# Convolution result stored with its two column parities side by side, and placed in pairs

## The chip, the cores and the metric

The kernel runs on all 8 cores of one Trainium2 chip, one launch. The batch of 16 images is split, two images to a core; the cores exchange nothing. The metric is the device time of the slowest core in microseconds. Engines are named as in the profile: PE (TensorE, matmuls), DVE (VectorE), ACT (ScalarE), POOL (GpSimd), and SP (SyncE), whose queue issues almost all DMAs.

## The reference, cut to what matters

The input `x` is (16, 64, 192, 192) in float32.

```python
xn = group_norm(x, 32 groups)                    # eps 1e-5
F_att, F_idt = xn[:, :16], xn[:, 16:]
k = (gelu(mean(F_att) @ w1.T + b1) @ w2.T + b2)  # per image and channel: a 3x3 filter
out = conv13x13(F_att, lk_filter) + depthwise3x3(F_att, k)
y = concat([out, F_idt], axis=channels)
return x + einsum('bchw,oc->bohw', y, fusion_w) + fusion_b
```

So 16 of the 64 channels go through a dense 13x13 convolution, to which an image's own 3x3 filter is added; then a 64x64 matrix mixes all channels in every pixel, and the input is added.

## The kernel before, in words

**Tiles and stages.** An image has 6 stages of 32 rows, so a core has 12 (S = 12, `s` = 0 to 11). A stage makes 8 blocks of 4 rows by 192 columns, called units; four units are a pixel tile of 16 rows. A pixel tile is one of R = 10 slots of `xr`: partitions 0 to 95 hold the 48 unconvolved channels (loaded by SP, two groups of rows), partitions 96 to 127 the 16 convolved channels of the same pixels. A slot is filled, fused, evacuated in place and stored, and then loaded again.

**The convolution.** PE computes it in blocks of 4 rows by 2 columns: the partitions of a result are 2 column positions x 4 rows x 16 channels, in four groups `g` of 32 partitions. In rows and in columns the even and odd parts are combined so that nine products of matmuls (k = 0 to 8, line 1096, 24 matmuls each in fp16, high and low parts) give the four results of row-block parity `q` and column parity `e`. DVE adds the products up (`add_product`, line 874): products 1 and 2 give `ab`, products 3 and 4 give both parities `e` of `y` for q = 0 and 1 (384 elements), products 5 to 8 are added into one parity each (192 elements, in place). Product 0 is copied out by ACT first (`share`, line 622).

**The copies around the change.** The four results of a stage are in `y`. The pixel tile wants, in each row, column `4n + 2*(g//2) + e`; so ACT's `place(s, q)` copies `y` into the tile's partitions 96 to 127 in eight instructions (two `e`, four `g`, line 643), each 32 partitions x 192 elements, written to every fourth word. In the last stage DVE takes ten of the sixteen copies (`place_rest`, line 883).

**Fusion.** `fuse` (line 1151) multiplies a unit's 128 partitions x 384 pixels by the channel matrix `wx` (fp32) into one of two PSUM banks; ACT evacuates it with the bias into the tile in place (line 631); DVE adds the input of the convolved channels (`add_rest`, line 893, in the last stage line 905), and SP stores the tile. The units of a stage are fused during the next stages, between the products of PE (after k >= 2; 8 or 12 units in a stage); the last stage's eight come at the end. A unit waits for the `place` of its row-block parity.

**Other work.** ACT also normalises the rows of the stage after next (line 592), takes its odd columns (605) and makes the fp16 high parts (`split_high`, lines 612 and 613). POOL makes differences of rows and columns (490 to 498) and the low parts (518). DVE takes the statistics of the pixel tiles of an image (line 753, twelve tiles); from them come, by a chain of small steps over PE, DVE and ACT (lines 821 to 844, square root at 664, PE at 1070 to 1078), `wx` and the bias. This chain stands in stage 2 for image 0 and in stage 8 for image 1; PE waits for it between products. It needs all twelve tiles of an image, four of which are loaded ahead of their turn into slots that just came free.

**Order.** Each engine's list is written out by hand, and all run in order. The list of ACT at the border of two stages is: `place(s-1, 0)` after the last product but one, `split_high(s+1)`, `place(s-1, 1)`, `share(s)`, then evacuations, normalising (k = 3, 4), odd columns (k = 5). DVE's `add_product` 3 and 4 wait until `y` was copied out in the stage before. SP runs through loads and stores in order; a tile's store waits for `add_rest`, a load for the store of the tile that was in its slot.

Of the kernel before, what the change touches and what calls it, by code (L numbers as in the profile page):

```python
# [24 lines left out]
ACT = mybir.ActivationFunctionType  # L25
# [19 lines left out]
NR = 4  # L45
# [3 lines left out]
S = B * T  # L49
NP = NR * NW  # L50
# [5 lines left out]
TA = TROWS // PH  # L56
# [3 lines left out]
TPS = ROWS // TROWS  # L60
# [6 lines left out]
XIDT = 2 * IDT  # L67
# [46 lines left out]
def pair_done(s, k):  # L114

    return NK * s + 1 + max(i for i, other in enumerate(product_order(s)) if other // PAIR == k // PAIR)


def fusions(s):

    first = sum(FUSE_STEP[p % T] for p in range(1, s))
    after = [[] for _ in range(NK)]
    n = FUSE_STEP[s % T] if s else 0
    k0 = FUSE_FIRST if s % T == 2 else FUSE_LATER

    k1 = NK if s < S - 1 else NK - 2
    for i in range(n):
        after[k0 + i * (k1 - k0) // n].append(divmod(first + i, NQ))
    return after
# [13 lines left out]
def load_of(i):  # L143

    return LOADS.index((i // TILES, i % TILES, False))
# [15 lines left out]
def build(nc, x, wbase, lkflat, consts, tap, out):  # L161
    with ExitStack() as ctx:
        def sb(name, shape, dt=F32):
            return ctx.enter_context(nc.sbuf_tensor(name, shape, dt))
# [4 lines left out]
        def sem(name):  # L169
            return ctx.enter_context(nc.semaphore(name))  # L170


        xr = sb("xr", [128, R, PIX])
# [16 lines left out]
        eab = edge[:, 3 * 4 * 256:3 * 6 * 256].rearrange("p (e b n) -> p e b n", e=3, b=2)  # L190
        s22 = sb("s22", [128, NP])
        ab = sb("ab", [128, 2, NP])
        y = sb("y", [128, 2, 2, NP])
        rest = sb("rest", [128, 2, PIX])
        cst = sb("cst", [128, NCONST])
        lk_all = sb("lk_all", [128, ATT * ATT * LK * LK // 128])
# [103 lines left out]
        post = sem("post")  # L300
        placed = sem("placed")
        placed_rest = sem("placed_rest")
# [9 lines left out]
        def product(k):  # L312
            return conv[:, k // PAIR, k % PAIR * NP:k % PAIR * NP + NP]
# [52 lines left out]
        def fused(g):  # L366
            return fus[:, bank_of(g), 0:HALF] if bank_of(g) < FUS_BANKS else conv[:, 0, 0:HALF]

        def place_at(s, q, e, g):

            n = load_of(TPS * s) % R
            tiles = xr[XIDT:128, n:n + TPS, :].rearrange("p s (a l n o) -> p s a l n o", a=TA, l=2, o=4)
            return (tiles[:, :, q:TA:2, g % 2, :, 2 * (g // 2) + e],
                    y[32 * g:32 * g + 32, e, q, :].rearrange("p (s a n) -> p s a n", s=TPS, a=TA // 2))

        def wait_tiles(eng, s):
            n = load_of(TPS * s)
            for m in range(n, n + TPS):
                eng.wait_ge(x_loaded[m % R], load_count(m))

        def of_vector(s, q, e, g):
            return s == S - 1 and (e == 0 or q == 1 and g % 2 == 1)

        @block.sync
        def _(sp):
# [186 lines left out]
        def _(act):  # L572
# [61 lines left out]
            def place(s, q):  # L634

                act.wait_ge(post, 8 * s + 6 + 2 * q)
                wait_tiles(act, s)
                for e in range(2):
                    for g in range(4):

                        if not of_vector(s, q, e, g):
                            dst, src = place_at(s, q, e, g)
                            last = nc.scalar.activation(dst, src, ACT.Copy)  # L643
                last.then_inc(placed, 1)

            def mids_high_of(b, j):
# [83 lines left out]
        def _(dve):  # L730
# [79 lines left out]
            def mids_low_of(b, j):  # L810
                dve.wait_ge(mids_high, 3 * b + mids_order(b).index(j) + 1)
                if j == JAB:
                    low_of(w_lo[:, JAB, :, 0, :, :], w_hi[:, JAB, :, 0, :, :], wab[:, :, :, :], mids_low)
                else:
                    tap_at = 1 if j == JA else 0
                    low_of(w_lo[:, j, :, 0, tap_at, :], w_hi[:, j, :, 0, tap_at, :], wf[:, :, 2 if j == JA else 1, :], mids_low)
# [39 lines left out]
            def add_product(s, k):  # L856

                dve.wait_ge(conv_done, pair_done(s, k))
                if k in (1, 2):
                    dve.wait_ge(shared_out, s + 1)  # L860
                    dst, src, in0 = ab[:, k - 1, :], s22[:, :], product(k)
                elif k in (3, 4):
                    dve.wait_ge(post, 8 * s + 2)
                    if s >= 1:

                        dve.wait_ge(placed, 2 * (s - 1) + k - 2)
                    dst, src = y[:, :, k - 3, :], ab[:, :, :]
                    in0 = product(k).rearrange("p (o n) -> p o n", o=1).to_broadcast([128, 2, NP])
                else:
                    e, q = (k - 5) % 2, (k - 5) // 2  # L870
                    dve.wait_ge(post, 8 * s + 3 + q)
                    dst = src = y[:, e, q, :]
                    in0 = product(k)
                nc.vector.scalar_tensor_tensor(out=dst, in0=in0, scalar=cscale[:, 0:1], in1=src, op0=ALU.mult, op1=ALU.add).then_inc(post, 1)  # L874

            def place_rest(q, e):

                dve.wait_ge(post, 8 * (S - 1) + 5 + 2 * q + e)
                wait_tiles(dve, S - 1)
                for g in range(4):  # L880
                    if of_vector(S - 1, q, e, g):
                        dst, src = place_at(S - 1, q, e, g)
                        last = nc.vector.tensor_copy(dst, src)
                if q == e:

                    last.then_inc(placed_rest, 1)

            def add_rest(i):

# [86 lines left out]
            for s in range(S):  # L976
                image, t = divmod(s, T)
                after = fusions(s)
                for k in range(NK):
                    if k == 0:  # L980
                        if t == 0 and image:
                            mids_low_of(image, JB)
                        if s == T - 3:
                            att_dev_of(1)
                    if k == 1:
                        if t == 2:
                            x_dev_of(image)
                        add_product(s, 1)
                    if k == 3:
                        if t == 2:  # L990
                            x_var_of(image)
                        add_product(s, 2)
                        if s == T - 3:
                            att_var_of(1)
                        if s == T - 3:
                            att_scales_of(1)
                        if s + 2 in EDGES:

                            dve.wait_ge(z_diff, s + 2)
                            zero_edge_rows(s + 2)  # L1000
                        add_product(s, 3)
                        if t == 2:
                            x_mix_of(image)
                    if k == 5:
                        add_product(s, 4)
                        if t == 2:
                            x_bias_of(image)
                        if s == 2:
                            for n in range(CHUNKS // 2):
                                chunk_statistics(1, n)  # L1010
                        if s == T - 3:
                            kernel_pre(1)
                        if s == T - 1:
                            mids_low_of(1, JAB)
                        add_product(s, 5)
                        if s == S - 1:
                            place_rest(0, 0)
                    if k == 7:
                        add_product(s, 6)
                        if s == 2:  # L1020
                            for n in range(CHUNKS // 2, CHUNKS):
                                chunk_statistics(1, n)
                            att_mean_of(1)
                        if s == T - 3:
                            kernel_of(1)
                        add_product(s, 7)
                        if s == S - 1:
                            place_rest(1, 0)
                    if k == 8:
                        add_product(s, 8)  # L1030
                        if s == S - 1:
                            place_rest(1, 1)
                    for _ in range(STATS.get((s, k), 0)):
                        tile_statistics(taken)
                        taken += 1
                    if k == 8:
                        if t == 1:
                            x_mean_of(image)
                        if s == T - 1:
                            mids_low_of(1, JA)  # L1040
                    if s == S - 1:
                        whole_tiles += tiles_after(after[k])
                    while whole_tiles and k % 2 == 0:
                        add_rest(whole_tiles.pop(0))
                    if s < S - 1:

                        whole_tiles += tiles_after(after[k])
# [215 lines left out]
```

## Time and profile before

| | |
|---|---|
| median of 3 runs (lowest to highest) | 389.16 us (388.04 to 389.42) |
| span of the profiled execution, slowest core | 386.7 us (cores: 384.2 to 386.7) |
| granted clock of PE, median of each die's cores | 0.951 and 0.947 |
| PE, ACT, DVE, POOL busy | 304.3, 264.6, 208.8, 156.6 us |
| DMA | 61.80 MB, mean 160 GB/s |

The span runs from the first to the last instruction of the profiled core; the time of a run is measured around it. For the profiled execution only its span is known; the median of the runs is 2.5 us above it. A page of the profile has the busy time of each engine (matmuls are pipelined, so PE's share is not a share of its peak), the span in 40 slices, the chain of work that ended last, and the costliest groups of instructions by line. The trace behind it is read by views: the waits of an engine, the timeline of one, groups by form (same shape), and the busy time in windows.

### The profile page before, as it was taken

To read this page: it belongs to the slowest core of one execution; us is meant where nothing else is said; L and a number is where in the kernel's file an instruction comes from. 1 tells how busy PE (TensorE), PEld (TensorE's weight loads), DVE (VectorE), ACT (ScalarE), POOL (GpSimd) and SP (SyncE) were. 2 spreads that over 40 slices of the span, in tenths; PEclk is the share of its full clock that TensorE was granted. 3 is DMA by queue.
4 is the path that set the end of the run, shared out by engine and by line. 5 is a ranking of instruction groups with operands and counts; after the bars stand their busy time and mean duration, and the time that the engine had idled before them with its cause. 6 is when DMAs were issued, how large, how long until landed. Compare 5 with 4: busy or idle time off the path is not lost.

```text
span 386.7 us, 7174 instructions; the slowest of 8 cores (384.2 to 386.7 us)
## 1 busy us (share of the span) xinstructions
PE 304.3 (79%) x2814; PEld 266.0 (69%) x2814; DVE 208.8 (54%) x353; ACT 264.6 (68%) x377; POOL 156.6 (41%) x94
## 2 busy tenths in 40 slices
PE   0020557999499999899799699999299899899981
PEld 0010547999487977788588488999178788688860
DVE  3669999757555456338268268361304414423572
ACT  1045914597797996996986963497959959458362
POOL 0028791852636406597408415406462263000000
PEclk9999986999699999999999889999689999999997
DMA  7999999995344589689999569969904835426546
GB/s 214 231 252 186 197 182 203 220 213 98 53 46 121 113 207 207 142 206 193 271 185 196 140 155 188 221 149 158 130 0 116 213 101 132 117 61 166 142 102 163
DMA packets 51105, 61.80 MB, mean 160 GB/s; under 512 B 5120, under 2 KB 49024, under 8 KB 51072
## 3 DMA queue, kind: packets, MB, share of 16 engines
q1 hardware_dynamic: 49824, 60.04, 73.5%
q10 hardware_dynamic: 1248, 1.31, 1.5%
q8 instruction: 22, 0.36, 0.4%
q14 instruction: 11, 0.09, 0.1%
HBM read 42.45 MB, written 18.87 MB: 159 GB/s over the span
## 4 chain that ended last, share of the span: by engine, by line
PE 29%; ACT 26%; issue 9%; DMA 5%; DVE 4%; POOL 2%; SPq 1%; DVEq 0%; ACTq 0%
PE conv L1096 16%; ACT xr L643 15%; PE fus L1151 12%; DMA xr<-in_x 5%; ACT z_hi L613 3%; DVE x_stats L753 2%; ACT z_f L592 2%; ACT xr L631 2%; ACT z_hi L612 1%; ACT s L622 1%; POOL zd L498 1%; SPq L329 1%; SPq L398 1%; ACT w_hi L581 0%; DVE xr L893 0%
## 5 line engine op out<-in xcount | busy, mean ns | idle before, releaser
L1096 PE MATMUL conv<-z_hi,w_hi 128*128 128x188 f16 (+1 forms) x864 | 219.9, 255 | 24.9 <-DVE z_lo L518 18.1
L1096 PE MATMUL conv<-z_lo,w_hi 128*128 128x188 f16 (+1 forms) x864 | 219.9, 254 | 0.0
L1096 PE MATMUL conv<-z_hi,w_lo 128*128 128x188 f16 (+1 forms) x864 | 219.6, 254 | 0.0
L643 ACT ACTIVATE xr<-y 32x192 f32<-32x192 f32 x182 | 99.4, 546 | 18.5 <-DVE y L874 16.2
L1096 PEld LDWEIGHTS conv<-z_hi,w_hi 128*128 128x128 f16 x864 | 87.5, 101 | 33.7 <-DVE z_lo L518 18.2
L1096 PEld LDWEIGHTS conv<-z_lo,w_hi 128*128 128x128 f16 x864 | 87.1, 101 | 13.7 <-issue 13.1
L1096 PEld LDWEIGHTS conv<-z_hi,w_lo 128*128 128x128 f16 x864 | 87.2, 101 | 0.6
L1151 PE MATMUL fus<-xr,wx 128*128 128x384 f32 x188 | 75.8, 514 | 13.7 <-ACT xr L643 7.4
L631 ACT ACTIVATE xr<-fus,bias 128x384 f32<-128x384 f32 x94 | 52.9, 578 | 49.0 <-PE fus L1151 47.3
L518 POOL TENSOR_TENSOR z_lo<-zd,z_hi 128x735 f16<-128x735 f32 x23 | 36.3, 1599 | 68.3 <-ACT z_hi L613 68.3
L753 DVE BATCH_NORM_STATS2 x_stats<-xr 96x6 f32<-96x512 f32 x72 | 44.1, 675 | 15.6 <-DMA xr<-in_x 15.4
L592 ACT ACTIVATE z_f<-z_f,shf,scl 64x2112 f32<-64x2112 f32 (+2 forms) x29 | 49.9, 1735 | 3.1 <-DVE shf L783 1.5
L1151 PEld LDWEIGHTS fus<-xr,wx 128*128 128x128 f32 x188 | 31.9, 196 | 26.8 <-issue 9.6
L893 DVE TENSOR_TENSOR xr<-xr,rest 32x1536 f32<-32x1536 f32 x22 | 40.9, 1857 | 14.1 <-ACT xr L631 11.7
L490 POOL TENSOR_TENSOR zx<-z_f,zx 128x539 f32<-128x539 f32 x10 | 17.7, 1774 | 74.0 <-ACT zx L605 73.7
L874 DVE SCALAR_TENSOR_TENSOR ab<-conv,cscale,s 128x192 f32<-128x192 f32 x24 | 9.5, 415 | 66.8 <-ACT s L622 52.8
L874 DVE SCALAR_TENSOR_TENSOR y<-conv,cscale,y 128x192 f32<-128x192 f32 x48 | 18.4, 410 | 35.2 <-PE conv L1096 35.0
L498 POOL TENSOR_TENSOR zd<-zx 128x735 f32<-128x735 f32 x21 | 34.3, 1654 | 1.8 <-DVE zx L491 1.0
L874 DVE SCALAR_TENSOR_TENSOR y<-conv,cscale,ab 128x384 f32<-128x384 f32 x24 | 14.6, 614 | 8.5 <-PE conv L1096 7.5
L518 POOL TENSOR_TENSOR z_lo<-zx,z_hi 128x735 f16<-128x735 f32 x12 | 19.1, 1588 | 0.0
L491 POOL TENSOR_TENSOR zx<-z_f,zx 128x539 f32<-128x539 f32 x10 | 19.0, 1902 | 0.0
L613 ACT ACTIVATE z_hi<-zd 128x1470 f16<-128x1470 f32 x12 | 17.0, 1419 | 0.0
(104 smaller groups left out, 183.1 us busy)
## 6 DMA issues: line engine op xcount, KB each, us to landing
xr<-in_x SPq DMA_DIRECT2D x60, 288.0 KB, 9.5
out<-xr SPq DMA_DIRECT2D x48, 288.0 KB, 3.7
z_f<-in_x SPq DMA_DIRECT2D x64, 132.0 KB, 9.5
rest<-in_x SPq DMA_DIRECT2D x48, 96.0 KB, 3.3
out<-xr SPq DMA_DIRECT2D x48, 96.0 KB, 3.6
xr<-in_x SPq DMA_DIRECT2D x6, 384.0 KB, 10.6
att_in<-in_x SPq DMA_DIRECT2D x6, 384.0 KB, 7.5
z_f<-in_x SPq DMA_DIRECT2D x14, 120.0 KB, 6.8
```

Of the source, the lines that this page charges most:

```text
L491: engine.tensor_tensor(zx[:, XO, :, :], z_f[:, s % 2, :, 2:ZC:4], odd, ALU.subtract).then_inc(z_cols, 1)
L498: last = engine.tensor_tensor(zd[:, j, :, :, :], zx[:, :, 2 * j:2 * j + 2 * ZR - 1:2, :], zx[:, :, 1:ZI:2, :], ALU.subtract)
L518: last = engine.tensor_tensor(z_lo[:, s % 2, j, :, :, :], at, z_hi[:, s % 2, j, :, :, :], ALU.subtract)
L592: last = nc.scalar.activation(at, at, ACT.Identity, bias=shf[a:b, image:image + 1], scale=scl[a:b, image:image + 1])
L613: nc.scalar.activation(z_hi[:, s % 2, 0:2, :, :, :].rearrange("p j e r n -> p (j e r n)"), zd[:, :, :, :, :].rearrange("p j e r n -> p (j ...
L631: nc.scalar.activation(xr[:, load_of(TPS * fs + u // TA) % R, HALF * (u % TA):HALF * (u % TA) + HALF], fused(g), ACT.Identity, bias=bias[: ...
L643: last = nc.scalar.activation(dst, src, ACT.Copy)
L753: last = nc.vector.bn_stats(x_stats[0:XIDT, 3 * (index % TILES) + h, :], xr[0:XIDT, n % R, 512 * h:512 * h + 512])
L874: nc.vector.scalar_tensor_tensor(out=dst, in0=in0, scalar=cscale[:, 0:1], in1=src, op0=ALU.mult, op1=ALU.add).then_inc(post, 1)
L893: nc.vector.tensor_tensor(at, at, rest[XIDT:128, i % 2, :], ALU.add).then_inc(rest_added, 1)
L1096: ins = nc.tensor.matmul(dst[:, :, n0:n1], w, z[:, par, j, e, p:p + NR, n0 + m:n1 + m], start=(first and i == 0 and n == 0), stop=(last an ...
L1151: nc.tensor.matmul(fused(g), wx[:, image, :], xr[:, n % R, HALF * (u % TA):HALF * (u % TA) + HALF], start=True, stop=True).then_inc(fuse_d ...
```

## The change

`y` gets the column parity as its innermost index. Both parities of a column then lie side by side, so that one copy takes both: a copy has 384 elements, read as one run and written in pairs to the tile, two adjacent words of every four. `place` has four copies in place of eight. The products on DVE write (and products 5 to 8 also read) every second word. In the last stage, DVE's share is now two whole copies for each `q` (g = 1 and 3), so `place_rest(0)` stands behind product 6 instead of product 5, and `place_rest(1)` behind product 8.

```diff
-        y = sb("y", [128, 2, 2, NP])
+        y = sb("y", [128, 2, NP, 2])
...
-        def place_at(s, q, e, g):
+        def place_at(s, q, g):
             n = load_of(TPS * s) % R
-            tiles = xr[XIDT:128, n:n + TPS, :].rearrange("p s (a l n o) -> p s a l n o", a=TA, l=2, o=4)
-            return (tiles[:, :, q:TA:2, g % 2, :, 2 * (g // 2) + e],
-                    y[32 * g:32 * g + 32, e, q, :].rearrange("p (s a n) -> p s a n", s=TPS, a=TA // 2))
+            tiles = xr[XIDT:128, n:n + TPS, :].rearrange("p s (a l n o) -> p (s a) l n o", a=TA, l=2, o=4)
+            col = 2 * (g // 2)
+            return (tiles[:, q:TPS * TA:2, g % 2, :, col:col + 2],
+                    y[32 * g:32 * g + 32, q, :, :].rearrange("p (r n) e -> p r n e", r=NR))
...
-        def of_vector(s, q, e, g):
-            return s == S - 1 and (e == 0 or q == 1 and g % 2 == 1)
+        def of_vector(s, g):
+            return s == S - 1 and g % 2 == 1
...
-                for e in range(2):
-                    for g in range(4):
-                        if not of_vector(s, q, e, g):
-                            dst, src = place_at(s, q, e, g)
-                            last = nc.scalar.activation(dst, src, ACT.Copy)
+                for g in range(4):
+                    if not of_vector(s, g):
+                        dst, src = place_at(s, q, g)
+                        last = nc.scalar.activation(dst, src, ACT.Copy)
...
-                    dst, src = y[:, :, k - 3, :], ab[:, :, :]
+                    dst, src = y[:, k - 3, :, :].rearrange("p n e -> p e n"), ab[:, :, :]
...
-                    dst = src = y[:, e, q, :]
+                    dst = src = y[:, q, :, e]
...
-            def place_rest(q, e):
-                dve.wait_ge(post, 8 * (S - 1) + 5 + 2 * q + e)
+            def place_rest(q):
+                dve.wait_ge(post, 8 * (S - 1) + 6 + 2 * q)
                 wait_tiles(dve, S - 1)
                 for g in range(4):
-                    if of_vector(S - 1, q, e, g):
-                        dst, src = place_at(S - 1, q, e, g)
+                    if of_vector(S - 1, g):
+                        dst, src = place_at(S - 1, q, g)
                         last = nc.vector.tensor_copy(dst, src)
-                if q == e:
-                    last.then_inc(placed_rest, 1)
+                last.then_inc(placed_rest, 1)
...
                         add_product(s, 5)
-                        if s == S - 1:
-                            place_rest(0, 0)
                     if k == 7:
                         add_product(s, 6)
+                        if s == S - 1:
+                            place_rest(0)
...
                         add_product(s, 7)
-                        if s == S - 1:
-                            place_rest(1, 0)
                     if k == 8:
                         add_product(s, 8)
                         if s == S - 1:
-                            place_rest(1, 1)
+                            place_rest(1)
```

## Rows read from the trace of the kernel before

**Rows 1.** The page, part 1: busy us (share of the span) xinstructions.

```profile
PE 304.3 (79%) x2814; PEld 266.0 (69%) x2814; DVE 208.8 (54%) x353; ACT 264.6 (68%) x377; POOL 156.6 (41%) x94
```

**Rows 2.** The page, part 4: the chain that ended last, by line.

```profile
PE conv L1096 16%; ACT xr L643 15%; PE fus L1151 12%; DMA xr<-in_x 5%; ACT z_hi L613 3%; DVE x_stats L753 2%; ACT z_f L592 2%; ACT xr L631 2%; ACT z_hi L612 1%; ACT s L622 1%; POOL zd L498 1%; SPq L329 1%; SPq L398 1%; ACT w_hi L581 0%; DVE xr L893 0%
```

**Rows 3.** Waits of PE, 96 to 380 us: in total, times, longest.

```profile
PE small L1078 <- DVE x_shift L837: 8.7, 2, 8.2
PE fus L1151 <- ACT xr L643: 7.4, 3, 3.6
PE small L1070 <- DVE x_st L821: 5.2, 1, 5.2
PE fus L1151 <- ACT xr L631: 4.9, 5, 1.2
PE fus L1151 <- issue: 1.3, 1, 1.3
```

**Rows 4.** Timeline of PE: start, us, instruction, [idle before <- releaser].

```profile
191.10 1.31 PE L1151 MATMUL fus<-xr,wx 128*128 128x384 f32 x2 [2.87 <-ACT xr L643]
...
195.50 0.84 PE L1151 MATMUL fus<-xr,wx 128*128 128x384 f32 x2
...
220.13 1.65 PE L1151 MATMUL fus<-xr,wx 128*128 128x384 f32 x2 [3.64 <-ACT xr L643]
...
225.41 0.94 PE L1151 MATMUL fus<-xr,wx 128*128 128x384 f32 x2
...
278.42 0.59 PE L1078 MATMUL small<-x_shift,cst 96*128 96x1 f32 x2 [8.24 <-DVE x_shift L837]
```

**Rows 5.** The chain in order of time, 195 to 206 us.

```profile
196.34 2.00 PE conv L1096 x24
198.34 0.67 PE fus L1151 x2
```

**Rows 6.** Busy time in windows: engines, granted PE clock, DMA share, GB/s.

```profile
220.00:225.00 5.00, 4.87 (x24) 3.84 (x25) 3.19 (x3) 4.41 (x6) 0.14 (x1) 0.50 0.02 4
```

**Rows 7.** Groups of ACT by form: busy us, mean ns, idle before.

```profile
L643 ACT ACTIVATE xr<-y 32x192 f32<-32x192 f32 x182 | 99.4, 546 | 18.5 <-DVE y L874 16.2
...
L613 ACT ACTIVATE z_hi<-zd 128x1470 f16<-128x1470 f32 x12 | 17.0, 1419 | 0.0
L605 ACT ACTIVATE zx<-z_f 128x539 f32<-128x539 f32 x12 | 14.2, 1182 | 1.9 <-DVE z_f L853 1.3 <-ACT z_f L592 0.4
...
L612 ACT ACTIVATE z_hi<-zx 128x735 f16<-128x735 f32 x12 | 9.9, 828 | 8.0 <-DVE zd L498 4.0 <-POOL zd L498 3.9
```

**Rows 8.** Timeline of ACT, 245 to 280 us.

```profile
251.71 4.46 ACT L643 ACTIVATE xr<-y 32x192 f32<-32x192 f32 x8 [5.24 <-DVE y L874]
...
268.57 0.83 ACT L612 ACTIVATE z_hi<-zx 128x735 f16<-128x735 f32 x1 [2.05 <-POOL zd L498]
```

**Rows 9.** Groups of DVE by form: busy us, mean ns, idle before.

```profile
L874 DVE SCALAR_TENSOR_TENSOR y<-conv,cscale,y 128x192 f32<-128x192 f32 x48 | 18.4, 410 | 35.2 <-PE conv L1096 35.0
L874 DVE SCALAR_TENSOR_TENSOR y<-conv,cscale,ab 128x384 f32<-128x384 f32 x24 | 14.6, 614 | 8.5 <-PE conv L1096 7.5
...
L883 DVE COPY xr<-y 32x192 f32<-32x192 f32 x10 | 3.3, 333 | 0.2
...
L498 DVE TENSOR_TENSOR zd<-zx 128x735 f32<-128x735 f32 x3 | 2.7, 922 | 0.1
...
L490 DVE TENSOR_TENSOR zx<-z_f,zx 128x539 f32<-128x539 f32 x2 | 2.2, 1115 | 1.1 <-ACT zx L605 1.1
```

**Rows 10.** Timeline of DVE, 245 to 253 us.

```profile
246.96 1.88 DVE L753 BATCH_NORM_STATS2 x_stats<-xr 96x6 f32<-96x512 f32 x3 [5.48 <-DMA xr<-in_x]
249.48 1.88 DVE L753 BATCH_NORM_STATS2 x_stats<-xr 96x6 f32<-96x512 f32 x3 [0.65 <-DMA xr<-in_x]
```

## The prediction

> **What bounds the kernel now.** I read the page first. TensorE (PE) is busy 79% of the span and ScalarE (ACT) 68%, so neither is plainly the bound [rows 1]; but the chain of work that ended last holds the copies `xr<-y` (L643) with 15% of the span, 58 us, the second-largest line after the matmuls [rows 2]. So next: how often does PE wait for those copies? The waits of PE from 96 us to the end are few: 7.4 us in 3 waits on L643 itself, 4.9 us in 5 waits on the evacuations L631, 8.7 us in 2 waits on the statistics chain (L837), 5.2 us once on L821, and 1.3 us in one wait that has no name [rows 3]. The reader is to see that a copy group of 58 us on the chain is worth far less to PE: almost all of it lies beside matmuls.
>
> The timeline of PE says where the long ones lie [rows 4]: they follow the first products of a stage, where the first fusions need `place(s-1,1)`, or need the fusion banks freed by evacuations that stand behind `place(s-1,1)` on ACT. Two of them cost twice. After 2.87 us idle the first fusion and the next product end 4.40 us after 191.10 (start of the next fusion at 195.50); after 3.64 us idle, 5.28 us after 220.13 (225.41). Undisturbed, the same two take 0.67 + 2.00 us [rows 5]. The granted clock from 220 to 225 us is 0.50, the lower level of 1.2 GHz [rows 6]. So the idles also cost 1.7 and 2.6 us of slow clock.
>
> **The pair copy.** Before: 182 copies on ACT of 32x192, 546 ns each [rows 7], eight to a `place`: 4.46 us for 8 [rows 8]. After: 92 on ACT of 32x384 (12 stages, two `place` each, four copies, less 4 that VectorE takes in the last stage). No row shows a pair written every 16 bytes, so it is bounded. The contiguous copies L613 and L612 differ by 735 elements and 591 ns: 0.80 ns an element, and a fixed part of 237 ns. A single written every 16 bytes (L643) then costs (546-237)/192 = 1.61 ns; the read at that stride (L605) costs (1182-237)/539 = 1.75. Lower end for the pair copy: 237 + 384 x 0.80 = 546 ns. Upper end: 237 + 384 x 1.61 = 855 ns. 1.61 is two slots of 0.80, as if each jump took a slot more that did nothing; a pair fills both slots of a jump. I take 0.55 us, which is also 192 jumps at 1.61, and keep 0.86; if each jump cost 0.81 on top of 384 slots it were 0.70. At 0.55 a `place` falls from 4.46 to 2.2 us: 2.2 off each, about 50 us of ACT in all.
>
> **VectorE pays.** The products (L874) now write single words every 8 bytes, and the last four of a stage read them so too. Before: 614 ns for 384 elements, 410 for 192. The nearest row is L490, which reads every fourth word: 1115 ns for 539, against 922 for 735 contiguous (L498). With the products' slope (614-410)/192 = 1.06 ns, L498 has a fixed part of 141 ns and L490 comes to 1.81 ns an element, 0.75 more [rows 9]. Lower end: nothing. Upper: 0.75 on the read and the write each. I take 0.75 once: +0.14 us on a product of 192, +0.29 on one of 384, 1.2 us a stage, 14 us in all. VectorE has room for it (54% busy [rows 1]) but three places are on the path: the last products ahead of L821, for which PE waited 5.2 us [rows 3], two of 384 and four of 192 = 1.15 us; the product ahead of `place(6,1)` and one of 384 in the statistics chain, 0.43 us; the tail, 0.15 us. Together 1.7 us; at the upper end 2.6 (every product +0.29).
>
> A rule that speaks against this edit: the row of L490 shows one strided read at +0.75 ns [rows 9]. The Trainium skill, "Vector Engine (DVE) Microarchitecture Reference", section "5.2 Measured stream behaviour on trn2", says that a VectorE port keeps its full rate only in runs of two or more adjacent words, and gives 2.50 ns an element where the destination alone makes small steps. An estimate from that page: +1.45 ns an element, +0.56 and +0.28 us a product, about 3.4 us on the path in place of 1.7, and a time of 371.7 in place of 370.
>
> **What goes, wait by wait.** ACT comes to `place(s-1,1)`'s end earlier by both `place` of a stage, 4.4 us, less what it waits for PE or for GpSimd's differences between them; at least 2.2.
> - The 5 waits on L631 (up to 1.2 us each): the evacuation stands behind `place`, all 4.9 us go [rows 3].
> - The shorter of the two waits on L837 (8.7 - 8.2): 0.45 us. ACT's square root stands behind two `place` [rows 3].
> - 191.10, on L643: 2.87 + 1.72 of clock = 4.6 us [rows 4].
> - 220.13, on L643: 3.64 + 2.60 = 6.2 us [rows 4].
> - 278.42, 8.24 us on L837: here the chain is on ACT. `place(6,1)` starts at 251.71, after the last statistics of image 1 (from 249.48, which waited for the DMA) and a product; then normalising, odd columns, GpSimd's differences (until 268.57, with `place(7,0)` beside them), the split, `place(7,1)`, the square root [rows 8, 10]. Two `place` lie on it: 4.4 us. The rest of the wait, and its slow clock, stay, as PE also comes earlier by then.
> - The third wait on L643: 7.4 - 2.87 - 3.64 = 0.87 us [rows 3, 4].
> - The tail, the 1.3 us without a name: the last fusions wait for `place(11,0)`, which has four copies on ACT and four on VectorE that were made earlier, behind product 5. Now ACT has two (1.1 us) and VectorE two, behind product 6 and ahead of 7 and 8: one single copy took 333 ns (L883), so two pair copies cost 0.67 to 1.33 us [rows 9]. Product 7 waits behind them, but 8 waits for the last matmuls anyway. Gain 1.0 us.
>
> Sum 22.4 us; less 1.7 for VectorE = 20.7. One discount: the chain into 251.71 begins with the stores and loads that the fusion at 220.13 releases, and its last loads land when the DMA is full. Bounds: none, or the whole wait of VectorE there, 5.48 + 0.65 us [rows 10]; I take a quarter, 1.5, as the requests of other stages move forward too. Leaves 19.2: span 386.7 - 19.2 = 367.5. The runs' median, 389.16, is 2.5 above the profiled span; with it, **370 us**.
>
> What hides the rest: of the 50 us that ACT saves, 30 fall beside matmuls; a stage with 12 fusions is 9 x 2.0 + 12 x 0.67 = 26 us of PE at full clock [rows 5], and ACT, at (264.6 - 50)/386.7 = 55% of the span, is further from that than before. What is late next is PE itself; after it the loads into image 1's tiles.
>
> **Rivals.**
> A: the pair costs two singles, 0.855 us. For it: nothing in the trace shows a second element of a jump free. Against it: 1.61 is two whole slots. `place` then saves 1.0 us: the five waits 4.9, 0.45, at 191.10 2.0 + 1.7, at 220.13 2.0 + half the clock 1.3, at 278.42 2.0, then 0.87 and 0.6 = 15.8; less 1.7 and 1.5 = 12.6, so 376.5 us.
> B: the loads don't move. The last two tiles of image 1 land at the same time as before because the DMA is full; all that was gained until 220 us waits at 278.42. For it: VectorE waited 5.48 us for those tiles [rows 10]. Against it: the loads are issued behind stores that the late fusion releases, and the DMA moved 4 GB/s from 220 to 225 us [rows 6]. Then only 4.4 - 0.43 at 278.42 and 2.3 + 0.87 + 1.0 - 0.15 behind it count: 8.0 us, 381 us.
> C, slower: a pair is two accesses on both sides. If reading `y` beside the paired writes costs what L605's stride costs above the contiguous rate, an element is 1.61 + 0.95 = 2.56 ns and a copy 1.22 us. The place is `place`, the deciding point is 1.09 us a copy (two old ones): the 58 us on the chain grow by 12%, +7 us, with VectorE's 1.7 it is 398 us. Against it: the source is contiguous in both kernels.
> D: the copies are at that deciding point and nothing moves except VectorE's 1.7 us: 391 us at most.
>
> **How the numbers follow.** Forecast 0.62, A 0.20, B 0.10, C 0.04, D 0.04. About 0.5% is what a measurement of this kernel can tell from no change. The forecast, A and B are faster: 0.92; same 0.04 (D), slower 0.04 (C). Low end: no VectorE cost and no discount leave 22.4 us, and 278.42's wait going whole would give 6 more with its clock: 361; I take 362. High end: B's 381, and one more. The forecast's own range is 362 to 375.
>
> **What would show it.** In the after trace: about 92 copies of 32x384 at 0.55 us (0.7 to 0.86 is A's side); products of 0.55 and 0.90 us on VectorE (0.41 and 0.61: no cost); no wait of PE on the copies at the fusions of stages 5 and 6, and no clock of 0.50 behind them; the wait on L837 near 278 less the time saved before it, still several us; the last statistics of image 1 ending some 12 us earlier (unmoved: B). A copy at 1.1 us or more makes the forecast wrong, as does a new wait of PE that none of these names.

## The result and the profile after

The changed kernel takes 373.45 us (median of 4 runs, 372.89 to 375.81); the kernel before, run beside it, 388.96 us (388.04 to 389.42). The ratio is 0.961, interval 0.958 to 0.964: faster by 3.9%, 15.5 us. The forecast was 370 us, so the sign and the range held and the size was 3.5 us short. The profiled execution took 373.95 us; its span is 372.2, 14.5 us below the span before.

The page of the changed kernel: busy time by engine, the chain that ended last by line, and groups by form. Line numbers move by a few between kernels: L642 is the copy, L873 the product, L1146 the fusion, L632 the evacuation.

```profile
PE 301.8 (81%) x2814; PEld 264.6 (71%) x2814; DVE 205.2 (55%) x347; ACT 217.5 (58%) x287; POOL 154.9 (42%) x94
...
PE conv L1091 22%; PE fus L1146 11%; DMA xr<-in_x 10%; DMA z_f<-in_x 6%; DVE w_lo L806 6%; SPq L329 4%; DVE xr L890 3%; SPq L356 3%; DMA rest<-in_x 3%; DMA out<-xr 2%; DVE x_stats L752 2%; SPq L406 2%; SPq L399 1%; ACT z_f L593 1%; ACT xr L642 1%
...
L642 ACT ACTIVATE xr<-y 32x384 f32<-32x384 f32 x92 | 50.6, 550 | 21.8 <-DVE y L873 20.6
...
L873 DVE SCALAR_TENSOR_TENSOR y<-conv,cscale,y 128x192 f32<-128x192 f32 x48 | 18.5, 411 | 43.0 <-PE conv L1091 42.8
...
L873 DVE SCALAR_TENSOR_TENSOR y<-conv,cscale,ab 128x384 f32<-128x384 f32 x24 | 14.6, 615 | 9.0 <-PE conv L1091 8.0
```

Half as many copies, each as long as one of the old ones (550 ns against 546 in [rows 7]), so ACT loses 47 us. The products cost what they cost before (411 and 615 ns against 410 and 614 in [rows 9]). On the chain the copies no longer stand among the first lines; the loads of the pixel tiles went from 5% [rows 2] to 10%, and two other loads (z_f, rest) came up.

PE's waits in the changed kernel, 90 to 380 us as all came some 6 us earlier there (in total, times, longest), the answer to [rows 3]:

```profile
PE small L1073 <- DVE x_shift L836: 6.0, 2, 3.3
PE fus L1146 <- ACT xr L632: 3.8, 1, 3.8
PE fus L1146 <- ACT xr L642: 3.5, 1, 3.5
...
PE conv L1091 <- DVE w_lo L806: 1.4, 1, 1.4
PE small L1065 <- DVE x_st L820: 1.4, 1, 1.4
PE fus L1146 <- issue: 0.2, 1, 0.2
```

Five short waits on evacuations became none; one of 3.8 us is new. Of three waits on the copies one is left, at its old place and of its old length. The timeline of PE shows both (start, length, instruction, idle before and releaser), and under it stands the window behind the first one (busy time by engine, granted clock, DMA share, GB/s):

```profile
210.48 1.65 PE L1146 MATMUL fus<-xr,wx 128*128 128x384 f32 x2 [3.55 <-ACT xr L642]
...
264.00 0.59 PE L1073 MATMUL small<-x_shift,cst 96*128 96x1 f32 x2 [3.34 <-DVE x_shift L836]
...
273.22 1.88 PE L1146 MATMUL fus<-xr,wx 128*128 128x384 f32 x4 [3.76 <-ACT xr L632]
```

```profile
210.00:215.00 5.00, 4.52 (x22) 3.57 (x23) 3.55 (x2) 4.76 (x6) 2.69 (x2) 0.50 0.80 225
```

The fusion at 210.48 is the one that waited 3.64 us at 220.13 [rows 4]. The copies in front of it are half as long, yet it still waits 3.55 us, and the clock behind it is still 0.50, the level of 1.2 GHz. Who holds it now stands on two other engines, DVE and then ACT, in their timelines:

```profile
195.79 1.88 DVE L752 BATCH_NORM_STATS2 x_stats<-xr 96x6 f32<-96x512 f32 x3 [8.22 <-DMA xr<-in_x]
...
202.06 0.74 DVE L873 SCALAR_TENSOR_TENSOR y<-conv,cscale,y 128x192 f32<-128x192 f32 x2
...
202.51 2.22 ACT L642 ACTIVATE xr<-y 32x384 f32<-32x384 f32 x4 [5.96 <-DVE y L873]
```

Read upwards: the four copies of `place(5,0)` started at 202.51 after 5.96 us without work, because the products that write `y` came at 202.06; these stood in DVE's list behind statistics of image 1, which waited 8.22 us for a tile's DMA. Why that tile came late stands in the chain that ended last (start, length, what):

```profile
171.32 10.48 DMA rest<-in_x
...
181.89 2.43 DVE xr L890
...
188.60 0.42 SPq L399
...
189.07 6.70 DMA xr<-in_x
...
195.79 0.07 DVE x_stats L752
```

A load of `rest` took 10.48 us, `add_rest` waited for it, SP's stores waited for `add_rest`, and the tile's load stands in SP's list behind these stores: it was issued at 188.60. Before the change SP issued the same load at 191.53:

```profile
191.53 3.71 SPq L398 DMA_DIRECT2D xr<-in_x  x6
```

PE was 11.1 us earlier there than before (184.36 for 195.50, in the table further down), and this load only 2.9. The new wait at 273.22 has the same form one queue further: the evacuation stood on ACT behind a normalisation that waited for its rows.

```profile
267.09 4.32 ACT L593 ACTIVATE z_f<-z_f,shf,scl 64x2112 f32<-64x2112 f32 x2 [4.41 <-DMA z_f<-in_x]
```

DVE's own waits for DMA say it in sum (the changed kernel first, then the kernel before, 96 to 380 us):

```profile
DVE x_stats L752 <- DMA xr<-in_x: 23.9, 5, 8.2
...
DVE xr L890 <- DMA rest<-in_x: 5.2, 1, 5.2
```

```profile
DVE x_stats L753 <- DMA xr<-in_x: 15.4, 4, 6.2
...
DVE xr L893 <- DMA rest<-in_x: 2.0, 1, 2.0
```

Together 17.4 us before and 29.1 after: DVE waits 11.7 us more for loads in a kernel that is 14.5 us shorter. The spans of the cores fit such a change of bound, though they don't show it by themselves: before, they lay within 2.5 us (384.2 to 386.7); now within 9.7.

```profile
core 1: 372.2 us, clock 0.956
...
core 6: 362.5 us, clock 0.939
```

PE's wait on the copies now runs from 0.3 us (core 6) to 4.6 us (core 2) over the eight cores; before, its longest was 3.6 to 4.1 us on each. The metric is the slowest core, so it gets the least of the gain.

### The profile page after: what moved, and what is told of

Read it like the earlier page. It is cut to its first block, busy times and chain, and to the rows that moved or that the text cites. A ratio compares the mean times of both kernels' runs of the same rounds, so it can differ in the third digit from the quotient of the medians.

```text
span 372.2 us, 7077 instructions; the slowest of 8 cores (362.5 to 372.2 us)
## 1 busy us (share of the span) xinstructions
PE 301.8 (81%) x2814; PEld 264.6 (71%) x2814; DVE 205.2 (55%) x347; ACT 217.5 (58%) x287; POOL 154.9 (42%) x94
## 4 chain that ended last, share of the span: by engine, by line
PE 35%; DMA 21%; DVE 19%; SPq 11%; issue 6%; ACT 5%; POOL 2%; DVEq 0%; ACTq 0%
PE conv L1091 22%; PE fus L1146 11%; DMA xr<-in_x 10%; DMA z_f<-in_x 6%; DVE w_lo L806 6%; SPq L329 4%; DVE xr L890 3%; SPq L356 3%; DMA rest<-in_x 3%; DMA out<-xr 2%; DVE x_stats L752 2%; SPq L406 2%; SPq L399 1%; ACT z_f L593 1%; ACT xr L642 1%
## 5 line engine op out<-in xcount | busy, mean ns | idle before, releaser
L632 ACT ACTIVATE xr<-fus,bias 128x384 f32<-128x384 f32 x94 | 53.6, 580 | 64.0 <-PE fus L1146 61.9
L1146 PE MATMUL fus<-xr,wx 128*128 128x384 f32 x188 | 76.4, 520 | 7.5 <-ACT xr L632 3.8
L519 POOL TENSOR_TENSOR z_lo<-zd,z_hi 128x735 f16<-128x735 f32 x23 | 38.2, 1682 | 63.0 <-ACT z_hi L614 63.0
L642 ACT ACTIVATE xr<-y 32x384 f32<-32x384 f32 x92 | 50.6, 550 | 21.8 <-DVE y L873 20.6
L752 DVE BATCH_NORM_STATS2 x_stats<-xr 96x6 f32<-96x512 f32 x72 | 44.1, 674 | 24.0 <-DMA xr<-in_x 23.9
L1146 PEld LDWEIGHTS fus<-xr,wx 128*128 128x128 f32 x188 | 32.7, 199 | 19.2 <-issue 6.0
L890 DVE TENSOR_TENSOR xr<-xr,rest 32x1536 f32<-32x1536 f32 x22 | 39.8, 1822 | 10.9 <-ACT xr L632 5.3
L491 POOL TENSOR_TENSOR zx<-z_f,zx 128x539 f32<-128x539 f32 x10 | 16.8, 1683 | 68.5 <-ACT zx L606 68.4
L873 DVE SCALAR_TENSOR_TENSOR y<-conv,cscale,y 128x192 f32<-128x192 f32 x48 | 18.5, 411 | 43.0 <-PE conv L1091 42.8
L499 POOL TENSOR_TENSOR zd<-zx 128x735 f32<-128x735 f32 x21 | 35.7, 1721 | 2.8 <-DVE zx L492 2.0
L873 DVE SCALAR_TENSOR_TENSOR ab<-conv,cscale,s 128x192 f32<-128x192 f32 x24 | 9.7, 417 | 48.5 <-ACT s L623 29.4
L873 DVE SCALAR_TENSOR_TENSOR y<-conv,cscale,ab 128x384 f32<-128x384 f32 x24 | 14.6, 615 | 9.0 <-PE conv L1091 8.0
L613 ACT ACTIVATE z_hi<-zx 128x735 f16<-128x735 f32 x12 | 9.9, 828 | 16.2 <-POOL zd L499 12.2
## 6 DMA issues: line engine op xcount, KB each, us to landing
xr<-in_x SPq DMA_DIRECT2D x6, 384.0 KB, 10.1
```

The lines of the kernel that those rows point to most:

```text
L499: last = engine.tensor_tensor(zd[:, j, :, :, :], zx[:, :, 2 * j:2 * j + 2 * ZR - 1:2, :], zx[:, :, 1:ZI:2, :], ALU.subtract)
L519: last = engine.tensor_tensor(z_lo[:, s % 2, j, :, :, :], at, z_hi[:, s % 2, j, :, :, :], ALU.subtract)
L632: nc.scalar.activation(xr[:, load_of(TPS * fs + u // TA) % R, HALF * (u % TA):HALF * (u % TA) + HALF], fused(g), ACT.Identity, bias=bias[: ...
L752: last = nc.vector.bn_stats(x_stats[0:XIDT, 3 * (index % TILES) + h, :], xr[0:XIDT, n % R, 512 * h:512 * h + 512])
L890: nc.vector.tensor_tensor(at, at, rest[XIDT:128, i % 2, :], ALU.add).then_inc(rest_added, 1)
L1146: nc.tensor.matmul(fused(g), wx[:, image, :], xr[:, n % R, HALF * (u % TA):HALF * (u % TA) + HALF], start=True, stop=True).then_inc(fuse_d ...
```

## Experiments

Ratios are against the kernel before, run on the same chip in the same rounds; the changed kernel's is 0.961. Unless said otherwise a kernel is the changed one with one edit. Theory 1 (theory A in the later expectations) is that the whole gain is ACT's shorter copies and that what is missing went to loads that now come late.

**The new layout with the old copies.**

```diff
-                for g in range(4):
+                for e in range(2):
+                  for g in range(4):
...
-                        last = nc.scalar.activation(dst, src, ACT.Copy)
+                            last = nc.scalar.activation(dst[:, :, :, e], src[:, :, :, e], ACT.Copy)
```

(DVE's copies in the last stage are split in the same way.)

> The changed kernel with its new layout of y, but each pair copy split by column parity into two copies of 192 single words (182 on ScalarE again, each now reading every second word and writing every fourth). Theory 1 (the gain is ScalarE's time in place): copies of 0.55 us, place back at 4.4 us, the five waits of PE on the evacuations back at 4.9 us, time 388 to 390, as before the change. Theory 2 (the layout itself, or how VectorE writes y, gives part of the gain): well under 388, about 380 for half of it. If the read at every second word costs as well, the copies are longer than 0.6 us and the time is over 390.

390.18 us, ratio 1.002 (0.999 to 1.005). A group of its page, and PE's waits:

```profile
L643 ACT ACTIVATE xr<-y 32x192 f32<-32x192 f32 x184 | 100.4, 546 | 20.5 <-DVE y L874 18.2
```

```profile
PE fus L1148 <- ACT xr L643: 8.6, 4, 3.6
PE fus L1148 <- ACT xr L632: 5.4, 6, 1.2
PE small L1067 <- DVE x_st L821: 5.2, 1, 5.2
```

With single copies the time is back, and the waits of [rows 3] nearly as they were, in the new layout. So the layout itself is worth nothing either way, the single that now reads every second word costs 546 ns as before, and all of the gain comes through ACT's copies.

**Half-length pair copies** (each pair copy in two of 192 elements; same elements, twice the instructions).

```diff
-                        last = nc.scalar.activation(dst, src, ACT.Copy)
+                        for r in range(0, NR, 2):
+                            last = nc.scalar.activation(dst[:, r:r + 2], src[:, r:r + 2], ACT.Copy)
```

> The changed kernel with each pair copy split by rows into two pair copies of 192 elements (96 pairs): as many copies as before the change, but in pairs. If a jump to the next pair costs 1.61 ns or an element 0.80 ns, beside a fixed part of 237 ns, a copy takes 0.39 us and place 3.1 us, between 4.46 and 2.2; theory 1 (ScalarE's time in place sets what is gained) then puts the time between the two kernels, about 379 to 383. If the loads from memory already bound the changed kernel where ScalarE is quick, part of the 0.9 us a place lies in their shadow and the time is nearer 376.

371.65 us, ratio 0.954 (0.949 to 0.960): missed; no loss, though a `place` is now 8 x 0.363 = 2.9 us and not 2.2.

```profile
L643 ACT ACTIVATE xr<-y 32x192 f32<-32x192 f32 x184 | 57.6, 363 | 23.7 <-DVE y L874 22.5
```

Two readings are open: at 2.9 us ACT has room, or the late loads hide the 0.7 us. The last experiment comes back to it. The row also gives the price of a copy: 192 and 384 elements in pairs are 96 and 192 jumps, 363 and 550 ns, so by these two rows 1.95 ns a jump and 176 ns fixed. The single copy then has (546 - 176)/192 = 1.93 ns a jump: the jump is paid and the second word rides along.

**Halving ACT's copies again by giving every second one to DVE, in all stages.**

```diff
-            return s == S - 1 and g % 2 == 1
+            return g % 2 == 1
```

(and `place_rest(s, q)` behind products 6 and 8 of every stage, with PE waiting for both counters.)

> The changed kernel with VectorE taking the copies of g = 1 and 3 in every stage, not only in the last: ScalarE's place falls from 2.2 to 1.1 us, VectorE gets two copies of 32x384 behind products 6 and 8 of each stage. Theory A (what is left at the fusions of stages 5 and 6 and at 264 to 273 us comes from tile and row loads that land late, with VectorE and SyncE queued behind them): no gain, 372 to 376, and PE waits at the same places. Theory B (ScalarE's list is still what comes last there): a gain of 4 to 8 us, 365 to 369.

381.44 us, ratio 0.980 (0.974 to 0.986): slower than the changed kernel, which neither theory had. Two such copies took 0.73 us where DVE had no neighbour; three views of this kernel follow, the group of copies, PE's waits, and the timelines of DVE and GpSimd:

```profile
L882 DVE COPY xr<-y 32x384 f32<-32x384 f32 x48 | 30.1, 628 | 1.2
```

```profile
PE small L1063 <- DVE x_st L820: 10.8, 2, 9.4
PE conv L1089 <- DVE w_lo L806: 4.8, 1, 4.8
```

```profile
178.06 2.30 DVE L882 COPY xr<-y 32x384 f32<-32x384 f32 x2
...
182.94 2.92 DVE L882 COPY xr<-y 32x384 f32<-32x384 f32 x2
...
175.18 4.59 POOL L499 TENSOR_TENSOR zd<-zx 128x735 f32<-128x735 f32 x2
...
182.41 3.24 POOL L519 TENSOR_TENSOR z_lo<-zd,z_hi 128x735 f16<-128x735 f32 x2 [2.64 <-ACT z_hi L614]
```

The two copies at 178.06 end at 180.36, about one free copy after GpSimd's differences (175.18 + 4.59 = 179.77); the two at 182.94 end at 185.86, just after GpSimd's splits (182.41 + 3.24 = 185.65). In these rows a DVE copy that falls into a GpSimd operation stands until it is over, and with it all that is behind it on DVE. PE waited 10.8 us for the statistics' results (`x_st`) in place of 1.4; ahead of them DVE's eight copies of the first two stages took 9.5 us (3.31, 0.73, 2.70 and 2.72 us for two), where 2.9 would have been their free time. The Trainium skill, "SBUF — State Buffer", section "SBUF: two separate sides", says of the pair of ports that these two engines share that a DVE instruction in a two-port mode, such as the fp32 `tensor_copy`, and a GpSimd instruction lock each other out: the one that starts first has the pair for the whole instruction. The trace agrees in the times: of the 48 copies the median is 358 ns, the longest 1929. So this run says nothing on how much ACT's copies still cost; it says that this way to shorten them costs more.

**Statistics of image 1 moved to the end of their stage** (stages 5 and 6), so that the products don't stand behind them.

```diff
-STATS = {..., (5, 3): 2, (5, 7): 2, (6, 3): 3, (6, 7): 3}
+LATE_STATS = {5: 4, 6: 6}
...
+                for _ in range(LATE_STATS.get(s, 0)):
+                    tile_statistics(taken)
+                    taken += 1
```

> The changed kernel with the statistics of image 1's tiles in stages 5 and 6 (two after k = 3, two after k = 7; three and three) moved behind everything else of their stage on VectorE, so that products and add_rest no longer queue behind statistics that wait for a tile's load. Theory A (late loads, through the order of VectorE's list): the waits of ScalarE on y in stages 5 and 6 (5.96 and 6.89 us) go, the wait of PE on the copies at the first fusions of stage 6 (3.55 us with 2.6 us of slow clock behind it) goes, and with earlier add_rest the row load for stage 10 comes earlier too: 362 to 368. Theory B (ScalarE's list is the bound): within 1 us of 373.5, as ScalarE has no less to do.

369.84 us, ratio 0.953 (0.944 to 0.962): above the expected band. The waits on the copies are gone from PE's list altogether and that on the shift fell to 0.9 us, as expected, but a new one stands in their place (PE, then ACT):

```profile
266.48 2.26 PE L1150 MATMUL fus<-xr,wx 128*128 128x384 f32 x3 [11.54 <-ACT xr L633]
...
260.36 4.32 ACT L594 ACTIVATE z_f<-z_f,shf,scl 64x2112 f32<-64x2112 f32 x2 [10.71 <-DMA z_f<-in_x]
```

Behind the statistics now stood `add_rest`, which releases the stores and with them the next row load; that load was issued at 245.78 us and ACT waited 10.71 us for it. The mechanism at 210.48 is shown by this run, on all eight cores of which PE no longer waits for the copies; the place chosen made another wait like it.

**The tiles' early loads put ahead of the raw rows on SP's queue** (stages 5 and 6).

```diff
-                if s + 3 < S:
-                    load_raw(sp, s + 3)
                 if s in (T - 1, T):
...
                         load_x(n + R)
+                if s + 3 < S:
+                    load_raw(sp, s + 3)
```

> The changed kernel with one swap in SyncE's list: in stages 5 and 6 the two early tile loads of image 1 stand ahead of the row load (z_f) for the stage three on, not behind it. Theory A (late loads set what is left): the tiles whose statistics hold up VectorE land some 4 us earlier in stage 6, PE's wait at 264 (3.3 us) shrinks or goes, while the row loads come later, so the wait at 273 (3.8 us) can grow: 369 to 373. Theory B (the DMA is simply full and the order doesn't matter): 373 to 375.

365.93 us, ratio 0.941 (0.935 to 0.946): 7.5 us better than the changed kernel, more than expected. PE's waits and DVE's wait for tiles:

```profile
PE small L1073 <- DVE x_shift L836: 4.8, 2, 2.4
...
PE fus L1146 <- ACT xr L642: 2.9, 1, 2.9
...
PE fus L1146 <- ACT xr L632: 0.7, 1, 0.7
...
DVE x_stats L752 <- DMA xr<-in_x: 18.0, 4, 5.8
```

Part of the lateness is order of issue on a queue that one can change without moving a byte less.

**Statistics behind the first chunk of the next stage, after `add_rest`.**

```diff
+LATE_STATS = {(6, 0): 4, (7, 0): 6}
...
+                    for _ in range(LATE_STATS.get((s, k), 0)):
+                        tile_statistics(taken)
+                        taken += 1
```

> The statistics of stages 5 and 6 moved again, to behind k = 0 of the next stage, after the add_rest of the last tile fused (in e4 that add_rest still stood behind them, with SyncE's store and the row load for stage 10 behind it: ScalarE waited 10.7 us for those rows, PE 11.5 us for the evacuations behind). Theory A: that row load is issued some 10 us earlier, most of the 11.5 us goes, 359 to 364, the fastest yet. If the row load is late because the DMA is full, and not because it was issued late: within 2 us of e4, 368 to 371.

364.32 us (one run of 369.25, three from 363.32 to 364.78), ratio 0.936 (0.931 to 0.940): theory A, at its upper edge. DVE's list order was worth 9 to 10 us of the changed kernel's time. PE's waits on the copies are again gone on all eight cores. The long wait of the run before, 8.6 to 11.5 us on its cores, did not go for the most part as expected: it is 5.3 to 8.3 us here, so the row load's late issue was only a part of it.

**The same move in the kernel before.**

> The kernel before the change, with nothing but the statistics moved as in e6. Theory A (the loads became late only because the copies got quicker; before, ScalarE came last nearly everywhere): of PE's waits only the 8.24 us at 278 shrinks, by the 5.2 us that place(6,1) waited for y, the rest stays: 382 to 386. If the order of the statistics was worth as much before: 374 to 378.

381.89 us, ratio 0.983 (0.978 to 0.988). Of PE's waits only one moved:

```profile
272.67 0.38 PE L1082 MATMUL small<-x_shift,cst 96*128 96x1 f32 x2 [2.14 <-DVE x_shift L838]
```

It was 8.24 us at 278.42 [rows 4]; the waits on the copies stayed (7.4 us in 3). So before the change the statistics held PE only at the shift; the wait at 220.13 was ACT's own. After the change the same move gives 9 to 10 us, not 7: the copies' saving had in part been handed to the statistics.

**A quarter of the pixel tiles' stores.** Only the first of a tile's four row groups is stored, so the output is incomplete and some 14 MB less move.

```diff
-            eng.dma_start(out_v[image, k, ch, TA * tile:TA * tile + TA, :],
-                          xr[part, load_of(i) % R, :] ...
+            eng.dma_start(out_v[image, k, ch, TA * tile:TA * tile + 1, :],
+                          xr[part, load_of(i) % R, 0:HALF] ...
```

> The changed kernel, but each store writes only the first of its tile's four groups of rows, so three quarters of the output are not written and the DMA moves 14 MB less; all waits and the number of DMAs stay. Theory A with a full DMA (the loads land late because stores and other loads share the DMA): the waits of VectorE for tiles, 24 us, at least halve and the time falls to 362 to 368. If the loads are late only because they are issued late, behind SyncE's and VectorE's lists: 371 to 374.

364.53 us, ratio 0.937 (0.931 to 0.942): the time is in the expected band, the waits are not halved.

```profile
DVE x_stats L752 <- DMA xr<-in_x: 18.3, 4, 7.3
...
DVE xr L890 <- DMA rest<-in_x: 0.7, 1, 0.7
```

Smaller stores help by 9 us, though DVE's wait for tiles falls only from 23.9 to 18.3. PE's wait on the copies is now 0 to 2.2 us over the eight cores, from 0.3 to 4.6, with every list in its old order. Smaller stores both free the DMA and finish sooner, which lets the loads that wait for them start; this run does not part the two.

**Both orders together** (tiles first on SP's queue, statistics behind the next stage's first chunk).

> e5 and e6 together on the changed kernel: tile loads ahead of the row load in stages 5 and 6, and the statistics of these stages behind k = 0 of the next. Theory A (late loads, through two in-order lists): the two orders attack different waits, so 358 to 363, below both. If both took away the same wait, 364 to 366.

362.69 us, ratio 0.933 (0.926 to 0.940). It is the fastest, 10.8 us below the changed kernel, though not separated from the statistics' move alone. PE's waits on the copies are gone; DVE waits once for a tile, 6.7 us, and what is left besides are loads of rows (PE's waits, then ACT's):

```profile
PE small L1077 <- DVE x_shift L837: 5.3, 2, 4.0
PE fus L1150 <- ACT xr L633: 5.0, 2, 4.0
...
ACT z_f L594 <- DMA z_f<-in_x: 18.8, 4, 6.2
```

**The same with half-length copies.**

> e9 with each pair copy split by rows into two of 192 elements, as in e2 (place 2.9 us, not 2.2). In e2 the longer place cost nothing. If that was because late loads covered it, then here, where they come earlier, it costs 1 to 4 us over e9. If ScalarE has room at 2.9 us anyway (it is not what PE waits for once place is under 3 us), it again costs nothing, within 1 us of e9.

362.75 us, ratio 0.932 (0.927 to 0.937): equal. With the tiles' late loads out of the copies' way a `place` of 2.9 us is still as good as one of 2.2, so the cover was not the tiles' loads. That ACT simply has room is the likely reading and not shown: in this run too ACT waits 18.8 us for loads of rows, and these may hide the 0.7 us.

## Why the prediction missed by what it missed

**The pair copy**: right in its sum, 0.55 us, 92 of them, a `place` at 2.2 us. Its split was wrong (237 ns and 1.61 a jump; the runs give 176 and 1.95), and rival A's 0.855 us did not happen. The sum does not hang on the split: both copies have 192 jumps, so they cost alike if the second word of a jump is free.

**VectorE's 1.7 us**: wrong. The step priced a destination at every second word like L490's read at every fourth, +0.75 ns an element. It is +1 ns an instruction. The estimate from the Trainium skill's figure for a destination in small steps ("Vector Engine (DVE) Microarchitecture Reference", section "5.2 Measured stream behaviour on trn2"), which made 371.7 us in the prediction, does not hold for this operation either: it comes to 0.69 and 1.17 us a product where the trace has 0.41 and 0.61, and the trace decides.

**The waits that were to go**: the five on evacuations, 191.10 and the third on the copies went whole; the tail's fell from 1.3 to 0.2 us against a forecast gain of 1.0. The shorter shift wait was to go and grew, 0.45 to 2.7 us, behind rows that ACT waited 4.73 us for. The long shift wait was to lose 4.4 of 8.24 us and lost 4.9, to 3.34.

**The wait on L821**: 5.2 us was to lengthen by VectorE's 1.15 and fell to 1.4. What the step missed stands on DVE's list: `share(1)` on ACT comes behind `place(0,1)`, and DVE's next product waits for it. Timelines of the kernel before (ACT's `s`) and of the changed one (ACT's `s`, then DVE's product behind it):

```profile
88.35 0.42 ACT L622 ACTIVATE s<-conv,cscale 128x192 f32<-128x192 f32 x1
```

```profile
82.40 0.42 ACT L623 ACTIVATE s<-conv,cscale 128x192 f32<-128x192 f32 x1
...
82.92 0.74 DVE L873 SCALAR_TENSOR_TENSOR ab<-conv,cscale,s 128x192 f32<-128x192 f32 x2 [1.98 <-ACT s L623]
```

ACT reaches it 5.95 us sooner: two `place` at 2.23 in place of 4.47 us, and 1.46 us because this execution's first matmul of the convolution came that much earlier (41.38 against 42.84), ahead of any changed instruction. (The first `place` starts 0.7 us sooner still, and a wait of 0.71 us for GpSimd behind it takes that back.) That head start is scatter: the first matmul lies between 41.21 and 43.06 us on the eight cores before, between 39.66 and 42.80 after. So a copy is on the path of DVE's statistics too, a gain of 3.8 us that the sum did not have. The experiments bear it out: with single copies this wait is 5.2 us again, with the half-length ones 1.8.

**The step that failed is the term for 220.13, 6.2 us; the discount of 1.5 us for late loads stood at another place.** The places of the same instructions on PE show where the sum left the track. Less the 1.46 us of head start:

| fusion or matmul of PE | before | after | gain, less 1.46 | forecast by then |
|---|---|---|---|---|
| behind the wait at 191.10 | 195.50 | 184.36 | 9.7 | 6.5 |
| at the wait of 220.13 | 220.13 | 210.48 | 8.2 | 10.1 |
| at the wait of 278.42 | 278.42 | 264.00 | 13.0 | 15.2 |
| end of the span | 386.7 | 372.2 | 13.0 | 19.2 |

(The forecast column adds the terms in order, with the clock of 220.13 counted behind it.) Until 195 us the change gave 3.2 us more than forecast. At 220.13 the wait should have been gone and was 3.55 us with the same slow clock, and 1.4 us more went to a wait on `w_lo` at 200.06. Behind 264 the forecast still had some 4 us to come; they came, and the new wait of 3.76 us at 273.22 with its slow clock (0.66 from 274 to 279 us) took them. Two places, 3.55 and 3.76 us, one cause: a load that lands after its reader's queue gets to it. The prediction had named it ("after it the loads into image 1's tiles"). At the place where it put the discount none was needed: the last statistics of image 1 ended 10.0 us earlier (239.43 against 249.48 [rows 10]), as the fusion at 210.48, behind which their loads are issued, came 9.65 us earlier. So rival B, by which these loads don't move, did not happen either. The discount was missing a stage earlier, where the load at 188.60 moved by 2.9 us and PE by 11.1. The prediction's error was to look for late loads only where DVE's statistics feed PE directly. In DVE's list the statistics also stand ahead of the products, and these feed the copies; the row that would have warned is [rows 8], where `place(6,1)` already waits 5.24 us for `y`, with the statistics' 5.48 us wait of [rows 10] just in front. There ACT's idle time ends with a DVE write, and DVE's own with a DMA, so shorter copies on ACT could not bring the start of the copies forward.

**Luck in the total.** That 370 us came within 3.5 us of the result is in part chance. In the trace the change is worth 13.0 us beside the head start, against 19.2 forecast. It would have been less without 3.8 us at L821 that no term held and a cost of 1.7 us on DVE that was not paid, and these made up for part of the 6.2 us at 220.13. Two of the prediction's own signs of a wrong path came true, a clock of 0.50 behind the fusion of 220.13 and waits of PE that it did not name (200.06 and 273.22).

What the runs show: moving the tiles' loads, the statistics (behind the next stage's first chunk) or both takes 7 to 11 us off the changed kernel; the statistics' move takes 7 off the kernel before. What stays open: how much of the late loads is a full DMA and how much issue order, since both a lighter DMA and a better order gave 7 to 10 us, and how long a `place` may be before PE feels it in these kernels, which lies between 2.9 us (no loss) and 4.46 (15 us).

## What to carry over

When a change shortens one engine's work, follow each wait that it should remove back past the engine that the wait names: the copies waited for products, the products for statistics, the statistics for a load, and only the part of the wait that is the copies' own length goes. Ask of each load behind the first gain what releases it, and whether that comes as much earlier as the work that needs it (here 2.9 us against 11.1); and look at every queue in which something waits for a load with other work behind it. Then the next cheap step is the order in those queues: here two reorderings gave 10.8 us on top of the 15.5.

## What was not expected of the hardware

- On ACT these copies to words 16 bytes apart are paid by the jump: 1.93 to 1.95 ns a jump beside 176 ns an instruction, for one word or two (363, 546 and 550 ns).
- A DVE product that writes (and reads back) every second fp32 word takes 411 ns where the contiguous one took 410, and 615 against 614.
- An fp32 copy on DVE beside GpSimd's two-operand work went from 0.36 us to as much as 1.93, ending just behind GpSimd's instruction.
